# Scores of two heads at once on two 32-row groups of TensorE, in ring slots two banks wide

### What is the reference?

```python
# layer 0                                    # layer 1: 16 key heads, rope on q and k
q = (xn @ wq.T + bq)   # 16 heads of 8
k = (xn @ wk.T + bk)   # 4 heads of 8
attn = softmax(einsum('bghnd,bhsd->bghns', q, k) * scaling)
x = x + einsum('bghns,bhsd->bghnd', attn, v) @ wo.T + bo + experts(xn)
xn = layernorm(x)
x = x + attention(xn) + fp4_ffn(xn)
```

### What does the change do?

The matmuls of "s" and "st" read 24 or 26 rows of one 32-row group in place of 128 rows, and each step now does two heads, on two neighbouring row groups and into two PSUM banks. `kst` holds four heads on the partitions, as `qst` does, with no zero rows; the zeros that were written to `q_d` by two DMAs at the start, and the memsets of `qst` and of most of `kst`, are gone. The ring has two slots of two banks. The maximum and the exponential read 128 x 1024 elements at once. The number of matmuls and their columns stay the same. The order of the steps is another one, with more exceptions for each engine.

```diff
+PAIRS = H // 2
...
 ORDER = [
-    ("s", 1, 0), ("s", 1, 1), ("s", 1, 2), ("st", 0, 0), ("st", 0, 1), ("s", 1, 3), ("hqt", 1, 0), ("s", 1, 4),
-    ("s", 1, 5), ("st", 0, 2), ("s", 1, 6), ("s", 1, 7), ("st", 0, 3), ("st", 0, 4), ("st", 0, 5), ("ln", 0, 0),
-    ("st", 0, 6), ("s", 1, 8), ("s", 1, 9), ("pv", 0, 0), ("st", 0, 7), ("la", 0, 0), ("st", 0, 8),
...
+    ("s", 1, 0), ("st", 0, 0), ("s", 1, 1), ("hqt", 1, 0), ("ln", 0, 0), ("s", 1, 2), ("st", 0, 1),
+    ("st", 0, 2), ("s", 1, 3), ("s", 1, 4), ("pv", 0, 0), ("la", 0, 0), ("st", 0, 3), ("s", 1, 5), ("xt", 0, 0),
+    ("s", 1, 6), ("st", 0, 4), ("pv", 0, 1), ("st", 0, 5), ("s", 1, 7), ("rt", 0, 0), ("ev", 0, 0),
+    ("st", 0, 6), ("st", 0, 7), ("m", 1, 0), ("qk", 0, 0), ("pv", 0, 2), ("pv", 0, 3), ("ev", 0, 1),
+    ("ot", 0, 0), ("ot", 0, 1), ("wt", 0, 0), ("at", 0, 0), ("st", 1, 0), ("st", 1, 1), ("wo", 0, 0),
+    ("st", 1, 2), ("ln", 1, 0), ("hqt", 1, 1), ("st", 1, 3), ("la", 1, 0), ("pv", 1, 0), ("v", 0, 0),
+    ("xt", 1, 0), ("xq", 1, 0), ("xq", 1, 1), ("xq", 1, 2), ("pt", 0, 0), ("st", 1, 4), ("st", 1, 5),
+    ("pv", 1, 1), ("xq", 1, 3), ("q", 1, 0), ("ev", 1, 0), ("st", 1, 6), ("st", 1, 7), ("q", 1, 1), ("s", 0, 0),
+    ("xqt", 1, 0), ("pv", 1, 2), ("fg", 1, 0), ("s", 0, 1), ("pv", 1, 3), ("ev", 1, 1), ("rope", 1, 0),
+    ("v", 1, 0), ("ot", 1, 0), ("ot", 1, 1), ("fh", 1, 0), ("s", 0, 2), ("s", 0, 3), ("fg", 1, 1), ("dn", 1, 0),
+    ("at", 1, 0), ("fh", 1, 1), ("moe", 0, 0), ("hid", 0, 0), ("s", 0, 4), ("moe", 0, 1), ("hid", 0, 1),
+    ("moe", 0, 2), ("hid", 0, 2), ("wo", 1, 0), ("s", 0, 5), ("moe", 0, 3), ("hid", 0, 3), ("s", 0, 6),
+    ("moe", 0, 4), ("hid", 0, 4), ("down", 0, 0), ("s", 0, 7), ("moe", 0, 5), ("hid", 0, 5), ("moe", 0, 6),
+    ("down", 0, 1), ("hid", 0, 6), ("down", 0, 2), ("hq", 1, 0), ("down", 0, 3), ("moe", 0, 7), ("moe", 0, 8),
+    ("down", 0, 4), ("moe", 0, 9), ("hid", 0, 7), ("moe", 0, 10), ("hid", 0, 8), ("down", 0, 5), ("hid", 0, 9),
+    ("m", 0, 0), ("moe", 0, 11), ("down", 0, 6), ("hid", 0, 10), ("moe", 0, 12), ("hq", 1, 1), ("hid", 0, 11),
+    ("moe", 0, 13), ("down", 0, 7), ("down", 0, 8), ("hq", 1, 2), ("hid", 0, 12), ("down", 0, 9),
+    ("moe", 0, 14), ("moe", 0, 15), ("down", 0, 10), ("hid", 0, 13), ("down", 0, 11), ("hid", 0, 14),
+    ("down", 0, 12), ("down", 0, 13), ("down", 0, 14), ("hid", 0, 15), ("keep", 1, 0), ("hq", 1, 3),
+    ("down", 0, 15),
 ]
...
 ELSEWHERE_ON = {
     "act": {
-        ("m", 1, 0): ("st", 0, 12),
+        ("m", 1, 0): ("st", 0, 6),
+        ("s", 0, 4): ("at", 1, 0),
+        ("hid", 0, 6): ("moe", 0, 8),
+        ("moe", 0, 13): ("down", 0, 7),
+        ("st", 1, 3): ("st", 1, 2),
+        ("dn", 1, 0): ("v", 1, 0),
     },
     "dve": {
         ("m", 0, 0): ("hid", 0, 10),
-        ("s", 0, 7): ("fh", 1, 1),
+        ("s", 0, 3): ("fh", 1, 1),
+        ("ln", 0, 0): ("s", 1, 2),
+        ("down", 0, 5): ("down", 0, 4),
+        ("st", 1, 6): ("xq", 1, 3),
+        ("xq", 1, 2): ("pt", 0, 0),
+        ("hid", 0, 15): ("down", 0, 12),
+        ("down", 0, 3): ("down", 0, 2),
+        ("fh", 1, 0): ("pv", 1, 3),
+        ("st", 0, 5): ("rt", 0, 0),
+    },
+    "pool": {
+        ("s", 0, 1): ("ot", 1, 1),
+        ("down", 0, 6): ("hid", 0, 9),
     },
 }
...
-BANKS = {"side": 2, "ring": 4, "group": 4}
+BANKS = {"side": 2, "ring": 2, "group": 4}
...
-        ring = [ps(f"ring{n}", [P, QT, TOK]) for n in range(BANKS["ring"])]
+        ring = [ps(f"ring{n}", [P, 2, QT, TOK]) for n in range(BANKS["ring"])]
...
-        kst = [sb(f"kst{l}", [P, H, TOK], F16) for l in range(2)]
-        zeros = sb("zeros", [H, 2, TOK], F16)
+        kst = [sb(f"kst{l}", [P, SLOTS, TOK], F16) for l in range(2)]
...
-        q_d = [dram(f"q_d{l}", (H, Q_ROWS, TOK), F16) for l in range(2)]
+        q_d = [dram(f"q_d{l}", (H, K_ROWS, TOK), F16) for l in range(2)]
...
         def constants(eng, link, l, n):
 
             if n == 0:
-                link(eng.memset(qst[l][:].bitcast(F32), 0.0))
-                link(eng.memset(kst[l][:].bitcast(F32), 0.0))
                 link(eng.memset(vaug[l][:], 0.0))
             else:
-                for r in range(GRP):
-                    link(eng.memset(kst[l][32 * r:32 * r + 32, r::GRP, :].bitcast(F32), M_ONES))
+                link(eng.memset(kst[l][:].bitcast(F32), M_ONES))
                 eng.memset(vaug[l][:, :, :, HD:HD + 1], 1.0).then_inc(consts_set[l], 1)
...
-            sp.wait_ge(zeros_set, 1)
-            for l in range(2):
-                sp.dma_start(q_d[l][:, K_ROWS:Q_ROWS, :], zeros[:]).then_inc(q_zeroed, 16)
-            sp.wait_ge(q_zeroed, 32)
-
...
-                sp.dma_start(q_d[l][:, 0:K_ROWS, :].rearrange("h r n -> h (r n)"),
+                sp.dma_start(q_d[l].rearrange("h r n -> h (r n)"),
                              qk16[l][:, 0:TERMS, :].rearrange("p t n -> p (t n)")).then_inc(q_stored[l], 16)
...
                 for r in range(GRP):
-                    sp.dma_start(qst[l][32 * r:32 * r + Q_ROWS, :, :], q_src[r]).then_inc(qk_stacked[l], 16)
+                    sp.dma_start(qst[l][32 * r:32 * r + K_ROWS, :, :], q_src[r]).then_inc(qk_stacked[l], 16)
...
-                    sp.dma_start(kst[l][32 * r:32 * r + K_ROWS, r::GRP, :], src).then_inc(qk_stacked[l], 16)
+                    sp.dma_start(kst[l][32 * r:32 * r + K_ROWS, :, :], src).then_inc(qk_stacked[l], 16)
...
                 pe.wait_ge(ring_read[h], v - 1)
                 for q in range(QT):
-                    last = pe.matmul(ring[h][:, q, :], qst[l][:, n // GRP, q * P:(q + 1) * P], kst[l][:, n, :],
-                                     start=True, stop=True)
+                    for u in range(2):
+                        at = 32 * (2 * (n % 2) + u)
+                        last = pe.matmul(ring[h][:, u, q, :], qst[l][at:at + K_ROWS, n // 2, q * P:(q + 1) * P],
+                                         kst[l][at:at + K_ROWS, n // 2, :], start=True, stop=True)
                 last.then_inc(ring_full[h], 1)
...
                 for kt in range(QT):
-                    last = pe.matmul(ring[h][:, kt, :], kst[l][:, n, kt * P:(kt + 1) * P], qst[l][:, n // GRP, :],
-                                     start=True, stop=True)
+                    for u in range(2):
+                        at = 32 * (2 * (n % 2) + u)
+                        last = pe.matmul(ring[h][:, u, kt, :], kst[l][at:at + Q_ROWS, n // 2, kt * P:(kt + 1) * P],
+                                         qst[l][at:at + Q_ROWS, n // 2, :], start=True, stop=True)
                 last.then_inc(ring_full[h], 1)
...
-                heads_read(sec, [("st", l, n) for n in range(GRP * s, GRP * s + GRP)])
+                heads_read(sec, [("st", l, n) for n in range(2 * s, 2 * s + 2)])
...
+                        g, gv = sec.unit("group", ("pv", l, n // 2))
                         act.wait_ge(ring_full[h], v)
-                        if n % GRP == 0:
+                        if n % 2 == 0:
 
                             act.wait_ge(group_done[g], gv - 1)
-                        act.activation(ex[:, g, n % GRP, :, :], ring[h][:], ACT.Exp,
+                        u = 2 * (n % 2)
+                        act.activation(ex[:, g, u:u + 2, :, :], ring[h][:], ACT.Exp,
                                        scale=SCALE[l]).then_inc(ring_read[h], 1)
...
-                            dve.memset(zeros[:], 0.0).then_inc(zeros_set, 1)
...
-                        dve.tensor_reduce(nm[l][:, n % GRP, n // GRP, :], ring[h][:], AX_X, ALU.max,
+                        u = 2 * (n % 2)
+                        dve.tensor_reduce(nm[l][:, u:u + 2, n // 2, :], ring[h][:], AX_X, ALU.max,
                                           negate=True).then_inc(ring_read[h], 1)
```

More of the change, by code:

```diff
@@ L137 @@
     ("tail", ("m", 1, 0)): [("hq", 1, n) for n in range(4)],
-    ("tail", ("st", 1, 7)): [("hqt", 1, 0)],
-    ("tail", ("st", 1, 10)): [("hqt", 1, 1)],
+    ("tail", ("st", 1, 3)): [("hqt", 1, 0)],
+    ("tail", ("st", 1, 5)): [("hqt", 1, 1)],
 }
@@ L372, in two_layers @@
         consts_set = [sem(f"consts_set{l}") for l in range(2)]
-        zeros_set, q_zeroed = sem("zeros_set"), sem("q_zeroed")
         x_loaded, xres_set, xkeep_set = sem("x_loaded"), sem("xres_set"), sem("xkeep_set")
@@ L461, in stack_qk @@
                     src = k_d[0].rearrange("s t n -> t s n") if l == 0 else k_src[r]
-                    sp.dma_start(kst[l][32 * r:32 * r + K_ROWS, r::GRP, :], src).then_inc(qk_stacked[l], 16)
+                    sp.dma_start(kst[l][32 * r:32 * r + K_ROWS, :, :], src).then_inc(qk_stacked[l], 16)
             def last_turned(sec, l):
-                step = ("st", l, H - 1)
+                step = ("st", l, PAIRS - 1)
                 if step not in sec.steps:
@@ L633, in _ @@
                     elif name == "m":
-                        heads_read(sec, [("s", l, n) for n in range(H - BANKS["ring"], H)])
+                        heads_read(sec, [("s", l, n) for n in range(PAIRS - BANKS["ring"], PAIRS)])
```

(7 more changed lines are left out.)

### What did one profiled run look like?

The page is one execution under the profiler, slowest core; times in us unless marked ns, Lnnn a source line. Parts: engine busy times, 40 slices in busy tenths (PEclk is TensorE's granted clock), DMA queues, the critical chain, the costliest instruction groups (busy, mean ns, idle before and its releaser), DMA issues.

```text
span 561.2 us, 12335 instructions
## 1 busy us (share of the span) xinstructions
PE 470.5 (84%) x4034; PEld 336.8 (60%) x4034; DVE 429.7 (77%) x1126; ACT 282.4 (50%) x601; POOL 153.1 (27%) x213
## 2 busy tenths in 40 slices
PE   3187969888997999898997899799988999789646
PEld 1065646755785569655785569646875579555324
DVE  5698379796888788787888788888889688846471
ACT  2321724268434783277434773377326853468034
POOL 4043304510263015500362024401352025301000
PEclk9997989999999999999999999999999999999769
DMA  6450014001310032001300122003300131000200
GB/s 194 117 165 2 2 49 142 4 1 51 116 40 1 24 101 76 2 1 49 131 22 0 41 83 76 2 2 94 105 2 1 51 105 41 3 4 1 67 3 11
DMA packets 30557, 27.81 MB, mean 50 GB/s; under 512 B 5088, under 2 KB 27840, under 8 KB 29504
## 3 DMA queue, kind: packets, MB, share of 16 engines
q1 hardware_dynamic: 30528, 27.44, 15.9%
HBM read 20.90 MB, written 6.52 MB: 49 GB/s over the span
## 4 chain that ended last, share of the span: by engine, by line
PE 54%; DVE 26%; ACT 7%; issue 6%; SPq 3%; DMA 3%; POOL 0%; DVEq 0%; ACTq 0%
PE pvb L583 10%; DVE nm L1091 9%; PE ring L554 7%; PE ring L565 6%; PE acc L675 5%; PE side L662 4%; PE side L664 3%; PE side L663 3%; PE side L682 3%; ACT ex L813 3%; PE side L702 2%; DVE hu L1104 2%; PE acc L714 2%; DVE f L941 2%; DVE fv L927 2%
## 5 line engine op out<-in xcount | busy, mean ns | idle before, releaser
L1091 DVE TENSOR_REDUCE nm<-ring 128x2 f32<-128x512 f32 x256 | 162.7, 683 | 18.9 <-PE ring L554 16.1
L813 ACT ACTIVATE ex<-ring 128x512 f32<-128x512 f32 x256 | 136.1, 610 | 29.5 <-PE ring L565 28.7
L886 POOL TENSOR_TENSOR hT<-hu,pb 128x256 f32<-128x256 f32 x128 | 98.8, 785 | 92.5 <-DVE hu L1104 78.9
L829 ACT ACTIVATE sg<-side 128x256 f32<-128x256 f32 x128 | 49.1, 383 | 123.5 <-PE side L664 123.5
L554 PE MATMUL ring<-kst,qst 128*128 128x256 f16 x512 | 88.6, 285 | 15.6 <-DMA kst<-k_d 11.8
L565 PE MATMUL ring<-qst,kst 128*128 128x256 f16 x512 | 83.2, 278 | 15.8 <-DVE nm L1091 9.7
L662 PE MATMUL side<-xT,wgu 128*128 128x256 f16 x256 | 70.9, 277 | 20.4 <-DVE hu L1104 20.0
L675 PE MATMUL acc<-wdn,hT 128*128 128x128 f32 x512 | 71.9, 279 | 1.1 <-POOL hT L886 1.1
L583 PE MATMUL pvb<-ex,vaug 128*32 128x256 f32 x1024 | 70.6, 385 | 1.9 <-ACT ex L813 1.3
L565 PEld LDWEIGHTS ring<-qst,kst 128*128 128x128 f16 x512 | 43.9, 101 | 45.2 <-DVE nm L1091 17.4
L1104 DVE TENSOR_TENSOR hu<-side,sg 128x256 f32<-128x256 f32 x128 | 51.8, 420 | 24.8 <-ACT sg L829 22.0
(11 more groups left out here) (145 smaller groups left out, 609.4 us busy)
## 6 DMA issues: line engine op xcount, KB each, us to landing
pb<-p_d SPq DMA_DIRECT2D x8, 1024.0 KB, 4.8
qst<-q_d SPq DMA_DIRECT2D x64, 52.0 KB
q_d<-qk SPq DMA_DIRECT2D x16, 192.0 KB, 2.6
kst<-k_d SPq DMA_DIRECT2D x64, 48.0 KB
wgu<-in_wgu_dram SPq DMA_DIRECT2D x1, 2048.0 KB, 8.5
k_d<-qk SPq DMA_DIRECT2D x8, 192.0 KB, 2.4
xin<-in_x_dram SPq DMA_DIRECT2D x8, 128.0 KB, 2.2
out_dram<-xout SPq DMA_DIRECT2D x8, 128.0 KB, 2.0
```

Of the source, the lines that this page charges most:

```text
L813: act.activation(ex[:, g, n % GRP, :, :], ring[h][:], ACT.Exp, scale=SCALE[l]).then_inc(ring_read[h], 1)
L829: act.activation(sg[:, n % HB, :], bank[:, 0:TOK], ACT.Silu, scale=1.0 / W_UP).then_inc(sg_set, 1)
L886: pool.tensor_tensor(hT[:, n % HB, :], hu[:, n % HB, :], pb[:, n // FC, :], ALU.mult).then_inc(hT_set, 1)
L1091: dve.tensor_reduce(nm[l][:, n % GRP, n // GRP, :], ring[h][:], AX_X, ALU.max, negate=True).then_inc(ring_read[h], 1)
```

### How long did it take before?

| | before |
|---|---|
| time, median of three runs | 563.72 us |
| profiled execution: span | 561.2 us |
| PE busy | 470.5 us (84%) |
| DVE busy | 429.7 us (77%) |
| ACT busy | 282.4 us (50%) |
| POOL busy | 153.1 us (27%) |
| granted TensorE clock, mean | 0.976 |
| 226 to 289 us, about one pass of the loop: PE, DVE, ACT busy | 57.42, 51.55, 34.66 of 63.00 us |
| chain of waits: PE, DVE, ACT | 54%, 26%, 7% |

### What was predicted before the run?

PE bounds the half around layer 1 and the experts, DVE the layer 1 maxima stage. Saving 2.1 us a pass, 17 over 8, plus 4 at the start, takes 563.7 to about 543 us, range 527 to 562.

### Faster or slower?

The kernel now needs 8.6% more time.

The kernel after takes 611.63 us, the median of four runs (609.86 to 614.40), beside 563.50 us for the kernel before. The ratio is 1.0861, with a 95% interval of 1.0824 to 1.0897: slower by 48 us.

What follows compares the result with a forecast made beforehand.

Steps and rivals of the forecast that it cites:

- A pair of heads takes 0.36 us in place of 0.44: PE-bound half around layer 1 and experts: overlapping score matmuls save 0.08 us a pair, 16 pairs, 1.6 us a pass.
- The overlap itself: Score matmuls on two row groups overlap in twos on PE: four take 0.22 us, not 0.44, before tiling cost.
- The price of entering and leaving the tiled form: On PE, entering and leaving the tiled form costs about 0.14 us, so a pair takes 0.36 us.
- Two slots of two heads cost 0.4 us a pass, and the order nothing: Score ring: readers wait for four matmuls, not two, costing 0.4 us a pass; the new order counted at nothing.
- 1.3 us a pass: DVE maxima: reading two heads at once saves about 0.08 us each, 1.3 us a pass, 0.9 counted on the path.
- The way to slower that the prediction named: Ring slots refill only after 1.15 us reads; DVE and ACT idle, some 3 us a pass, 572 us; slower 0.13.
- DVE sets the pace at 0.61 us a maximum: Stage of layer 1 maxima and layer 0 exponentials: DVE sets the pace, 5.47 us for 9 maxima.
- 4 us at the start from the zeros and memsets: Kernel start: the 3.75 us wait for the zeros goes, with the memsets perhaps 4 us saved.

Runs made afterwards that it cites:

- the kernel with tiles in half B: New order, two-bank slots and 128-row score matmuls, but those of layer 1 exponentials and layer 0 maxima on 24 or 26 rows: 583.86 us.

### Why was the prediction wrong?

The forecast was 543 us, 21 us faster, and the kernel became 48 us slower. The main cause is TensorE's clock. With the score matmuls on 24 or 26 rows it falls to 1.2 GHz, half of its full rate, after waits of PE, and it is there for some 24 to 30 us of each pass. That is an estimate from the mean clock: 0.27 x 2 x 27.2 us in the half of a pass with the layer 1 maxima and layer 0 exponentials, and 0.11 x 2 x 41.2 to 0.18 x 2 x 43.8 us in the other, busy half. The mean granted clock went from 0.976 to 0.824. With the score matmuls back over 128 rows, and the new order, wide slots and two-head reads kept, the clock was 0.970 and the time 581.4 us.

- **A pair of heads takes 0.36 us in place of 0.44, which saves 1.6 us a pass.** The term was priced at full clock, and nothing in it asked whether that clock would still be granted. That is the step that failed. The busy half of a pass (layer 1 exponentials, layer 0 maxima, most of the experts) takes 38.1 us with these tiles at clock 1.00, but 41.3 at 0.88 and 43.8 at 0.82. In the kernel after, its six whole passes took 253.2 us, some 24 more than they would at 38.1 each. With tiles in the busy half alone the kernel took 583.9 us; with tiles in the other half as well it took 611.6. Of these 28 us some 18 are the same busy half at a lower clock (253.2 us against 235.2). Nearly 12 lie in the other half (27.2 us a pass against 25.4), and they can be part clock and part changes of form; no run parts them.
- **The overlap itself.** It is real: at full clock the tiles saved 0.9 us in the busy half of a pass (39.0 to 38.1), where 1.6 was forecast. The price of entering and leaving the tiled form was seen in the old trace, at 0.14 us a step. It measured about 0.2 us (score matmuls 0.32 in place of 0.22 us, the next one 0.21 in place of 0.11). A step that stands alone gains next to nothing.
- **Two slots of two heads cost 0.4 us a pass, and the order nothing.** Mis-sized. With the old slots the new order alone cost 4.9 us (567.9 us), more than half a microsecond a pass. Slots of two banks with two-head reads brought it to 581.4, another 13.5 us, although the reads save work: DVE's maxima took 154.4 us of busy time in place of 162.7, where 1.3 us a pass had been forecast, while DVE's idle time in front of them rose from 18.9 to 37.0 us. The way to slower that the prediction named, slots refilled only after a long read, fits this: between steps PE waits 0.5 us for a two-head read in the kernel with 128 rows. It was the smaller part of the loss. The 572 us given for it do not follow from its 3 us a pass, which over 8 passes and with 4 us less at the start make about 584.
- **DVE sets the pace at 0.61 us a maximum in the stage of the layer 1 maxima.** The row read for it, 5.47 us for nine maxima at 27 us, belongs to the first layer 0 maxima, before the loop. In the stage itself DVE was the busiest engine, with 20.7 of 23.3 us, so the view of the stage stands, and the sum does not rest on it.
- **4 us at the start from the zeros and memsets.** It came to nothing. The zeros left the chain, and the wait for the expert weights and their split took its place, as the chain of waits of the kernel after shows:

```profile
5.87 12.40 DMA wdn<-in_wdn_dram
18.29 3.62 ACT wgu L770
21.94 4.43 DVE wgu L962
...
26.50 2.27 DVE nm L1100 x2
```

The maxima begin at 26.5 us; in the kernel before they began at 27.0.

**That rows, and not idle time or changes of form alone, hold the clock** rests on three runs of the otherwise unchanged kernel: 128 rows gave clock 0.976 and 563 us, 64 rows 0.901 and 607 us, 24 or 26 rows 0.806 and 651 us. The last two change form equally often. Where the layer 1 maxima begin, PE waited 1.15 us for DVE with 128 rows and 1.19 us with 64. The clock stayed at 1.00 behind the first wait and fell to 0.50 behind the second. And the most idle time of PE in the half with the layer 1 maxima, 5.0 of 25.4 us at clock 1.00, belongs to the kernel with 128 rows and the new order and slots; the slower ones with tiles have 4.7 of 27.2 and 4.7 of 27.9 us. What stays open is what exactly is counted. Two 128-row matmuls added to each tiled step, 0.22 us at full clock, raised the mean clock from 0.82 to 0.87 and more, but the kernel took 648.6 us.

### What carries over to other kernels?

Packing small contractions on row groups can be paid for with the clock: before counting the overlap as a gain, look for stretches where PE also waits, and try the untiled form there. Here that brought 611.6 us to 583.9, and 128 rows everywhere to 581.4. Count 0.1 us for entering and 0.1 for leaving the tiled form, so put tiled steps next to each other. Merging PSUM slots two and two, with a reader twice as long, was not neutral with two engines that read the ring in turn (13.5 us): compare the idle time in front of both readers.

### What was not expected of the hardware?

- In these runs the granted clock went with how many rows the score matmuls use, not only with PE's busy time. In the kernel after it stayed at 0.50 through stretches in which PE was busy for 3.9 and 4.0 of 4 us. In the matmuls over 128 rows one operand holds zeros outside the 32 rows of its head, and still the clock held (0.976 and 0.970), where 24 or 26 rows without these zeros gave 0.806 and 0.824.
- Eight matmuls of 24 rows in two neighbouring steps, on four row groups, took 0.34 us at full clock, the entry into the tiled form included; a single step of four took 0.32. In the chain of waits of the kernel with tiles in half B:

```profile
281.37 0.32 PE ring L571 x4
...
284.64 0.34 PE ring L571 x8
```

- The clock fell twice in a pass, and each time it stayed low for longer than the waits before it. In one pass of the kernel after PE waited 2.05 us, and the clock was at 0.50 from about 256 to 273 us. It was then back at 1.00 for some 6 us, PE waited 0.80 and 0.73 us, and the clock was at 0.50 again from about 280 to 287 us, with PE busy all the time. Sixteen pv matmuls, which no edit touched, took 1.86 us in that second stretch and 1.00 us behind it.
